# Decoder block on eight cores: scores contracted over a group's 32 rows, with one masked copy of the keys

## Chip, cores and metric

One Trainium2 chip, one program on its 8 cores, each with its own batch elements. The metric is the device time in microseconds (us) of one execution, that of the slowest core. PE is TensorE, DVE VectorE, ACT ScalarE, POOL GpSimd, SP SyncE; PEld is TensorE's loading of weights.

## What is computed

A decoder of four layers on `x` [16, 128, 128] (batch, tokens, features) and a context of the same shape, in fp32. Each layer has an attention on itself, one on the context, and a feed-forward part, each behind a layernorm and added to `x`. Attentions have 16 heads of 8 features. The core of the reference, cut:

```python
# layer 0: rotary, causal
scores = einsum('bhqd,bhkd->bhqk', q, k) / scale; attn = softmax(where(causal, scores, -inf))
# layer 0, feed-forward: a butterfly of 9 stages up, GELU, 9 stages down
# layer 1, cross: the same scores with a mask; layer 2, cross: relu on q, k and v, no mask
# layer 2, self: relative positions
AC = einsum('bhid,bhjd->bhij', q + u_bias, k)
BD = _rel_shift(einsum('bhid,hjd->bhij', q + v_bias, rp))
attn = softmax((AC + BD) * scale)
# layer 2, feed-forward: an attention of its own beside experts
# layer 3, self: geodesic
cos = einsum('bhsd,bhtd->bhst', l2norm(q), l2norm(k))
attn_score = (1 + arccos(clip(cos))) ** (-3.2)      # then normalised by its row and column sums
# layer 3, feed-forward: 8 experts of 128 -> 512 -> 128, two per token
```

## The kernel before, in words

**Tiling.** Each core has two batch elements, lanes 0 and 1, of 128 tokens by 128 features, so that one element's activation is one tile. A third, short lane (2) carries the first 8 tokens of batch 0 through layer 0, since a filter in layer 1 depends on them on every core. A lane passes through the functions `rope_attention`, `retention`, `butterfly_mlp` (layer 0), `filter_and_code`, `masked_attention`, `linear_mixture` (1), `relative_attention`, `relu_attention`, `mixture_and_attention` (2), `geodesic_attention`, `single_attention`, `mlp_mixture` (3). Every fp32 matmul leaves two records in the trace.

**Scores.** The 16 heads are handled in 4 groups `g` of 4, one PSUM bank of 512 columns per group (tile `core`, `bank(g)`). The feature axis lies on the 128 partitions, so a head has 8 rows and a group 32. To have four heads' scores out of one product, the keys are copied with a mask: `kX` holds 16 blocks of 128 columns, block h being the keys with all rows zero but those of head h. `scores` (L412 to L420) multiplies the queries `qk`, all 128 rows, by the 512 columns of its group:

```python
nc.tensor.matmul(by_head(out, PER_GROUP), qk[u][:, 0:n], masked_keys(u, g), start=mask is None, stop=True)
```

In the two masked attentions (causal in layer 0, the given mask in layer 1) a bf16 product of the mask with an identity (L418) goes into the same bank ahead of each. The copies are made on POOL by `spread_keys` (L1441 to L1447), four operations of 128x512 per element and attention, or on DVE by `mask_keys` (L811 to L814) in the geodesic attention and for lane 2. `cosines` (L433 to L438) is the same product on normalised keys. `position_scores` (L400 to L410) multiplies the queries with their bias, `qvT`, by a table of positions `rel`, which has the same 16 masked blocks for each of two halves (`later`); DVE makes that table in eight operations (L1827 in `position_table`) in the tile `stages`, once the butterfly no longer needs it.

**Behind the scores.** DVE takes the row maximum and subtracts it (L832, L833); PE transposes (L428); ACT takes the exponential (L1202); PE multiplies by the values in tiles of 32 columns, two products per pair of heads (`values_of`, L445); ACT copies (L1207), PE transposes back (L468). In `relative_attention` the position scores are taken by ACT and DVE (L1196, L840), written to a DRAM tile `shift` with rows of one length (L1642) and read with rows of another (L1654), which shifts them; DVE adds them to the scores (L852 to L854).

**Beside the elements.** In layer 0 the butterfly's matrices are built on the chip: products of stage blocks on PE (L1681), copies on ACT (L1906) and DVE (L1815), and for the last two stages elementwise products on POOL (L1490, L1493, L1571, `down_mine`, `down_others`) and DVE. A cast of the bias rows to bf16 in three parts (L1780) runs on DVE, and `lift` (L1583, L1586 on POOL, L1755 on PE) folds the positions' constants into weights of layer 3.

**The order.** Nothing is scheduled by the machine. Each engine runs generators, one for each lane and some for the side work, and a string per engine in `ORDER` says whose next step comes, digit by digit:

```python
def interleave(order, programs):
    for lane in order:
        next(programs[int(lane)])
    for program in programs:
        for _ in program:
            pass
```

For PE 3 is the butterfly's up side, 4 its down side, 5 the position table, 6 the fractal dimension, 7 `lift`, 8 the biases. SP's string has the order of the shift's writes and reads. What is left when a string ends is run lane after lane. Semaphores carry the waits; `expanded[u]` counts masked copies, and `scores` waits for one more at each group.

## Time and profile before

| | us |
|---|---|
| three runs | 343.68, 345.29, 345.56; median 345.29 |
| profiled execution, slowest core (5), span | 344.3 |
| spans of the eight cores in it | 329.2 to 344.3 |
| busy on core 5: PE, DVE, ACT, POOL | 263.6, 190.1, 120.8, 69.3 |

The page gives the profiled execution no time beside its span, from the first to the last instruction of its slowest core. An engine's busy time is the union of its instructions; shares are of the span. The granted clock is the mean of TensorE's, 1 being 2.4 GHz. A row of the groups gives a line, its engine, operation, output and inputs with their shapes, count, busy time, mean ns of one, and how long the engine stood idle ahead of it and for whom.

### The profile page before, as it was taken

How to read it: one execution, taken by the hardware profiler on the slowest of the kernel's cores; microseconds unless marked ns; L12 is line 12 of the kernel's file. 1: busy time of each engine (PE TensorE's matmuls, PEld its weight loads, DVE VectorE, ACT ScalarE, POOL GpSimd, SP SyncE). 2: the span in 40 equal slices, each digit the busy share in tenths (PEclk: the TensorE clock that was granted, in tenths of full speed). 3: DMA queues.
4: the chain of work that ended last, by engine and by line, in shares of the span. 5: the costliest groups of instructions: out<-in, count | busy, mean ns of one | idle time of the engine just before them, and what ended most of it. 6: DMA issues, size and time to landing. Idle time of an engine off the chain costs nothing.

```text
span 344.3 us, 4206 instructions; the slowest of 8 cores (329.2 to 344.3 us)
## 1 busy us (share of the span) xinstructions
PE 263.6 (77%) x1540; PEld 180.6 (52%) x1540; DVE 190.1 (55%) x533; ACT 120.8 (35%) x250; POOL 69.3 (20%) x100
## 2 busy tenths in 40 slices
PE   0899799999797789984991798896567025779995
PEld 0768488966454545533540465453222014569894
DVE  2499934456914558366531968766686525260303
ACT  1115100048571512412320243323258992324140
POOL 4861501000605010515304001440100000110000
PEclk9999855569699959996797599999786655559998
DMA  7999900000000000066058000000000000000000
GB/s 182 309 349 330 319 8 0 2 0 1 0 3 2 2 0 0 2 183 122 1 132 168 6 0 2 0 3 0 1 0 0 0 2 0 0 0 2 1 2 15
DMA packets 11318, 18.50 MB, mean 54 GB/s; under 512 B 561, under 2 KB 9793, under 8 KB 10657
## 3 DMA queue, kind: packets, MB, share of 16 engines
q1 hardware_dynamic: 11298, 18.23, 18.7%
q8 instruction: 12, 0.20, 0.2%
q14 instruction: 8, 0.07, 0.1%
HBM read 14.96 MB, written 3.28 MB: 53 GB/s over the span
## 4 chain that ended last, share of the span: by engine, by line
PE 52%; DVE 24%; ACT 9%; DMA 8%; issue 3%; SPq 2%; POOL 1%; DVEq 0%
PE core L1681 7%; PE own L575 5%; PE core L409 5%; PE core L419 4%; PE own L585 4%; DVE pT L833 4%; PE own L445 4%; DVE hs L832 3%; PE core L428 3%; PE core L1755 3%; DMA bias_rest<-in_biases 3%; DMA shift<-pT 3%; DMA sx<-shift 2%; DVE bias_bf L1780 2%; PE core L437 2%
## 5 line engine op out<-in xcount | busy, mean ns | idle before, releaser
L1438 POOL TENSOR_TENSOR rs<-mv,minus_half 128x1 f32<-128x1 f32 (+1 forms) x27 | 14.7, 551 | 180.3 <-DVE mv L769 180.3
L1445 POOL TENSOR_TENSOR kX<-qk,first 128x512 f32<-128x512 f32 x40 | 42.1, 1081 | 44.4 <-ACT qk L1173 33.3
L419 PE MATMUL core<-kX,qk 128*128 128x512 f32 (+1 forms) x88 | 45.3, 621 | 1.1 <-ACT sx L1202 0.8
L1202 ACT ACTIVATE sx<-core 128x512 f32<-128x512 f32 (+1 forms) x44 | 23.4, 560 | 45.2 <-PE core L428 41.0
L428 PE MATMUL core<-first,pT 128*128 128x128 f32 x160 | 25.3, 296 | 12.0 <-DVE pT L854 8.3
L942 DVE SCALAR_TENSOR_TENSOR x_all<-own,gate,x_all 128x128 f32<-128x128 f32 x48 | 16.7, 348 | 30.1 <-PE own L585 24.5
L428 PEld LDWEIGHTS core<-first,pT 128*128 128x128 f32 x160 | 19.8, 152 | 20.2 <-DVE pT L854 8.9
L445 PE MATMUL own<-sx,v 128*32 128x128 f32 (+1 forms) x416 | 20.3, 293 | 12.5 <-DVE v L1016 12.1
L832 DVE TENSOR_REDUCE hs<-core 128x4 f32<-128x512 f32 (+1 forms) x36 | 22.5, 624 | 10.6 <-PE core L419 10.6
L445 PEld LDWEIGHTS own<-sx,v 128*32 128x32 f32 (+1 forms) x416 | 15.0, 119 | 17.4 <-DVE v L1016 13.4
L419 PEld LDWEIGHTS core<-kX,qk 128*128 128x128 f32 (+1 forms) x88 | 16.5, 202 | 14.4 <-issue 11.6
L833 DVE TENSOR_TENSOR pT<-core,hs 128x512 f32<-128x512 f32 (+1 forms) x36 | 22.5, 625 | 0.6
L355 PE MATMUL own<-first,xn 128*128 128x128 f32 (+1 forms) x24 | 8.5, 364 | 18.4 <-DVE xn L775 10.0
L1418 ACT ACT_TABLE_LOAD x13 | 16.7, 1283 | 10.2 <-PE own L508 8.0
L575 PE MATMUL own<-xnT,later 128*128 128x128 f32 x128 | 17.6, 302 | 1.0 <-DVE x_all L942 0.8
L1161 ACT COPY xnT<-own 128x128 f32<-128x128 f32 (+1 forms) x24 | 6.0, 258 | 33.6 <-PE own L355 33.4
L575 PEld LDWEIGHTS own<-xnT,later 128*128 128x128 f32 x128 | 16.9, 213 | 1.4 <-DVE x_all L942 1.0
L409 PE MATMUL core<-stages,qvT 128*128 128x512 f32 x32 | 16.6, 656 | 1.1 <-ACT sx L1202 0.7
L355 PEld LDWEIGHTS own<-first,xn 128*128 128x128 f32 (+1 forms) x24 | 4.0, 174 | 22.9 <-DVE xn L775 9.9
L1240 ACT ACTIVATE pT<-own 128x512 f32<-128x512 f32 x16 | 9.6, 598 | 15.8 <-PE own L575 15.8
L585 PE MATMUL own<-later,pT 128*128 128x128 f32 x128 | 14.8, 275 | 0.0
L585 PEld LDWEIGHTS own<-later,pT 128*128 128x128 f32 x128 | 14.4, 191 | 0.0
(274 smaller groups left out, 480.3 us busy)
## 6 DMA issues: line engine op xcount, KB each, us to landing
later<-in_later SPq DMA_DIRECT2D x1, 2404.5 KB, 21.0
later<-in_later SPq DMA_DIRECT2D x1, 2244.0 KB, 28.1
stages<-in_stages SPq DMA_DIRECT2D x2, 1024.0 KB, 13.3
later<-in_later SPq DMA_DIRECT2D x1, 2048.0 KB, 33.2
sx<-shift SPq DMA_DIRECT2D x8, 256.0 KB, 4.6
shift<-sx SPq DMA_DIRECT2D x4, 384.0 KB, 4.5
shift<-pT SPq DMA_DIRECT2D x4, 384.0 KB, 4.3
stages<-in_stages SPq DMA_DIRECT2D x2, 512.0 KB, 9.6
```

Of the source, the lines that this page charges most:

```text
L409: nc.tensor.matmul(bank(b), qvT[u][:, later:later + SEQ], head_positions(g, later), start=True, stop=True)\
L419: nc.tensor.matmul(by_head(out, PER_GROUP), qk[u][:, 0:n], masked_keys(u, g), start=mask is None, stop=True)\
L428: last = nc.tensor.transpose(out, rows, ident)
L445: last = nc.tensor.matmul(own[u][rows:rows + 32, t * 128:t * 128 + n], v32[u][0:n, pair, 2 * b:2 * b + 2, :], sx[u][0:n, h * 128:h * 128 + ...
L575: last = nc.tensor.matmul(plane(own[u], c), field("L3_ffn_W1")[:, a:a + 128], xnT[u][:, :], start=True, stop=True)
L585: last = nc.tensor.matmul(plane(own[u], i), plane(pT[u], i * 4 + c), field("L3_ffn_W2")[:, a:a + 128], start=(c == 0), stop=(c == 3))
L832: yield from self.after(nc.vector.tensor_reduce(m, s, AX, ALU.max))
L833: nc.vector.tensor_tensor(group_heads(summed[u], g, n), s, per_head(m, n), ALU.subtract)\
L942: return nc.vector.scalar_tensor_tensor(out=self.x[u], in0=y, scalar=gate[u][:, e:e + 1], in1=self.x[u], op0=ALU.mult, op1=ALU.add)
L1202: nc.scalar.activation(group_heads(sx[u], g, n), group_heads(core, g, n), ACT.Exp, scale=HSCALE)\
L1445: nc.gpsimd.tensor_tensor(masked_keys(u, g), qk[u][:, None, 128:256].to_broadcast([128, PER_GROUP, SEQ]), rows_of_heads(g, SEQ), ALU.mult) ...
L1681: last = nc.tensor.matmul(out[:, at], plane(stage_matrices(i), c), source[:, at], start=True, stop=True)
```

## The change

The masked copy becomes compact. A constant `head_of` that had a column for each of 16 heads has four, for a head's place in its group, so one operation of 128x512 writes every group's copies at once: in the rows of group g stand that group's four masked blocks. Then the product of group g contracts over those 32 rows alone (`group_rows(g)`), queries and keys, into the same bank of 512 columns. The same holds for the cosines and for the position scores, whose table is made in two operations, not eight. `expanded` is waited for once per attention. The mask products keep all 128 rows.

The five strings of `ORDER` are written anew (`int(lane, 16)` allows more than ten generators). In the core of the diff below two of the strings are cut away to their first lines.

```diff
@@ ORDER
     "gpsimd":
-        "02144323000303011111220050000011011111010000010000111110111110000011111010101",
+        "21013410432303210210511001010110010101100101010",
     "sync":
-        "20000111101",
+        "12101010010",
...
@@ -94,7 +93,7 @@
 def interleave(order, programs):
 
     for lane in order:
-        next(programs[int(lane)])
+        next(programs[int(lane, 16)])
     for program in programs:
         for _ in program:
             pass
@@ -210,7 +209,7 @@
         stages = sb("stages", [128, 2 * INNER_STAGES * HIDDEN0])
-        rel = stages[:, 0:HEADS * REL]
+        rel = stages[:, 0:PER_GROUP * REL]
         up_mine, up_others = (sb(f"up_{n}", [128, HIDDEN0]) for n in ("mine", "others"))
         down_mine, down_others = (sb(f"down_{n}", [128, HIDDEN0]) for n in ("mine", "others"))
         minus_half = sb("minus_half", [128, 1])
@@ -247,7 +246,7 @@
         ctxT = lane_sb("ctxT", [DIM, SEQ])
         qk = lane_sb("qk", [DIM, 4 * SEQ])
         qvT = lane_sb("qvT", [DIM, SEQ + 1])
-        kX = [sb(f"kX{u}", [DIM, HEADS * TOKENS[u]]) for u in LANE_RANGE]
+        kX = [sb(f"kX{u}", [DIM, PER_GROUP * TOKENS[u]]) for u in LANE_RANGE]
         sx = lane_sb("sx", [SEQ, HEADS * SEQ])
         pT = lane_sb("pT", [SEQ, HEADS * SEQ])
         v32 = lane_sb("v32", [SEQ, HEADS // 2, 4, SLOT])
@@ -284,7 +283,7 @@
 
             per_layer = [(x_done, 1), (retained, 1), (var_ready, 3), (rstd_ready, 3), (xn_ready, 3),
                          (psum_for_act, 5), (act_for_pe, 4), (dve_for_pe, GROUPS), (psum_for_dve, GROUPS + 4),
-                         (proj_psum, 1), (v_ready, 1), (k_ready, 1), (expanded, GROUPS), (shifted_psum, GROUPS),
+                         (proj_psum, 1), (v_ready, 1), (k_ready, 1), (expanded, 1), (shifted_psum, GROUPS),
                          (probs_ready, GROUPS), (att_ready, 1), (h_psum, 1), (h_ready, 1), (kernel_ready, 1)]
             for s, n in per_layer:
                 seen.count[s[u].num] = n
@@ -323,17 +322,16 @@
             half = by_head(position[g // 2][u][:, :], HEADS // 2)
             return half[:, g % 2 * PER_GROUP:g % 2 * PER_GROUP + PER_GROUP, later * 128:later * 128 + 128]
 
-        def head_positions(g, later):
-
-            at = (later * GROUPS + g) * 512
-            return rel[:, at:at + 512]
-
-        def masked_keys(u, g):
-            return by_head(kX[u][:, :], HEADS)[:, g * PER_GROUP:g * PER_GROUP + PER_GROUP]
-
-        def rows_of_heads(g, n):
-
-            return head_of[:, g * PER_GROUP:g * PER_GROUP + PER_GROUP, None].to_broadcast([128, PER_GROUP, n])
+        def head_positions(later):
+
+            return rel[:, later * 512:later * 512 + 512]
+
+        def masked_keys(u):
+            return by_head(kX[u][:, :], PER_GROUP)
+
+        def rows_of_heads(n):
+
+            return head_of[:, :, None].to_broadcast([128, PER_GROUP, n])
 
         class TensorStages:
 
@@ -406,18 +404,20 @@
                 taken = bd_ready_late[u] if later else bd_ready[u]
                 self.take_bank(b, taken)
                 self.seen.next(taken)
-                nc.tensor.matmul(bank(b), qvT[u][:, later:later + SEQ], head_positions(g, later), start=True, stop=True)\
+                nc.tensor.matmul(bank(b), qvT[u][group_rows(g), later:later + SEQ], head_positions(later)[group_rows(g), :],
+                                 start=True, stop=True)\
                     .then_inc(bd_psum_late[u] if later else bd_psum[u], 1)
 
             def scores(self, u, g, mask=None, n=SEQ):
 
-                self.wait(expanded[u])
+                if g == 0:
+                    self.wait(expanded[u])
                 self.take_bank(g, probs_ready[u], g + 1)
                 out = bank(g)[0:n, 0:PER_GROUP * n]
                 if mask is not None:
                     nc.tensor.matmul(by_head(out, PER_GROUP), ident_bf[:, 0:n], over_four(mask, n), start=True, stop=False)
-                nc.tensor.matmul(by_head(out, PER_GROUP), qk[u][:, 0:n], masked_keys(u, g), start=mask is None, stop=True)\
-                    .then_inc(scores_psum[u], 1)
+                nc.tensor.matmul(by_head(out, PER_GROUP), qk[u][group_rows(g), 0:n], masked_keys(u)[group_rows(g)],
+                                 start=mask is None, stop=True).then_inc(scores_psum[u], 1)
 
             def transposed_scores(self, u, g, n=SEQ):
 
@@ -432,10 +432,11 @@
 
             def cosines(self, u, g):
 
-                self.wait(expanded[u])
+                if g == 0:
+                    self.wait(expanded[u])
                 self.take_bank(g, scores_taken[u], g + 1)
-                nc.tensor.matmul(by_head(bank(g), PER_GROUP), qk[u][:, 128:256], masked_keys(u, g), start=True, stop=True)\
-                    .then_inc(scores_psum[u], 1)
+                nc.tensor.matmul(by_head(bank(g), PER_GROUP), qk[u][group_rows(g), 128:256], masked_keys(u)[group_rows(g)],
+                                 start=True, stop=True).then_inc(scores_psum[u], 1)
 
             def values_of(self, u, g, n=SEQ):
 
@@ -803,23 +804,22 @@
                 nc.vector.memset(value_slots(u)[0:n, :, :, HDIM:HDIM + 1], 1.0).then_inc(slots_ready[u], 1)
                 if n == SEQ:
                     self.seen.next(k_ready[u])
-                    self.seen.next(expanded[u], GROUPS)
+                    self.seen.next(expanded[u])
                 else:
                     self.wait(k_ready[u])
                     yield from self.mask_keys(u, qk[u][:, 128:128 + n], n)
 
             def mask_keys(self, u, keys, n=SEQ):
-                for g in range(GROUPS):
-                    nc.vector.tensor_tensor(masked_keys(u, g), keys[:, None, :].to_broadcast([128, PER_GROUP, n]),
-                                            rows_of_heads(g, n), ALU.mult).then_inc(expanded[u], 1)
-                    yield
+                nc.vector.tensor_tensor(masked_keys(u), keys[:, None, :].to_broadcast([128, PER_GROUP, n]),
+                                        rows_of_heads(n), ALU.mult).then_inc(expanded[u], 1)
+                yield
 
             def keys_elsewhere(self, u):
 
                 self.seen.next(kv_psum[u])
                 self.seen.next(v_ready[u])
                 self.seen.next(k_ready[u])
-                self.seen.next(expanded[u], GROUPS)
+                self.seen.next(expanded[u])
 
             def heads_of(self, t):
                 return t.rearrange("p (h d) -> p h d", h=HEADS)
@@ -1441,10 +1441,9 @@
             def spread_keys(self, u):
 
                 self.wait(k_ready[u])
-                for g in range(GROUPS):
-                    nc.gpsimd.tensor_tensor(masked_keys(u, g), qk[u][:, None, 128:256].to_broadcast([128, PER_GROUP, SEQ]),
-                                            rows_of_heads(g, SEQ), ALU.mult).then_inc(expanded[u], 1)
-                    yield
+                nc.gpsimd.tensor_tensor(masked_keys(u), qk[u][:, None, 128:256].to_broadcast([128, PER_GROUP, SEQ]),
+                                        rows_of_heads(SEQ), ALU.mult).then_inc(expanded[u], 1)
+                yield
 
         def all_layers(s, u):
             n = TOKENS[u]
@@ -1823,12 +1822,11 @@
                     dve.wait_ge(rel_psum, 1)
                     for later in range(2):
                         table = bank(2)[:, later * SEQ:later * SEQ + SEQ]
-                        for g in range(GROUPS):
-                            last = nc.vector.tensor_tensor(by_head(head_positions(g, later), PER_GROUP),
-                                                           table[:, None, :].to_broadcast([128, PER_GROUP, SEQ]),
-                                                           rows_of_heads(g, SEQ), ALU.mult)
-                            if later == 0 or g < GROUPS - 1:
-                                yield
+                        last = nc.vector.tensor_tensor(by_head(head_positions(later), PER_GROUP),
+                                                       table[:, None, :].to_broadcast([128, PER_GROUP, SEQ]),
+                                                       rows_of_heads(SEQ), ALU.mult)
+                        if later == 0:
+                            yield
                     last.then_inc(rel_ready, 1)
                     yield
 
@@ -1985,7 +1983,7 @@
     return {
         "ident": np.eye(128),
         "causal": np.where(j <= i, 0.0, MASKED),
-        "head_of": (np.arange(DIM)[:, None] // HDIM == np.arange(HEADS)[None, :]),
+        "head_of": (np.arange(DIM)[:, None] // HDIM % PER_GROUP == np.arange(PER_GROUP)[None, :]),
         "parity": parity.T,
         "minus_later_groups": -1.0 * (np.arange(96)[:, None] // 32 > np.arange(2)[None, :]),
         "head_ones": np.ones((SCALES[-1] ** 2 // DIM, 128)),
```

What the new strings move is seen in the order of the instructions. First POOL at the front, behind the first powers of the layernorm (`rs`), in the kernel before; `lift`, `down_mine`, `down_others`, `wide_in` are side work, `kX` the masked copies of the first attention:

```order
L1438 TENSOR_TENSOR rs<-mv,minus_half 128x1
L1583 COPY lift<-first 128x128
L1586 TENSOR_SCALAR lift<-first 1x128
L1490 TENSOR_TENSOR down_mine<-wide_in,first 128x512
L1493 TENSOR_TENSOR down_others<-wide_in,first 128x256 x2
L1432 TENSOR_TENSOR ctx_sq<-ctx_all 8x128
L1571 TENSOR_TENSOR wide_in<-down_mine,down_others 128x512
L1445 TENSOR_TENSOR kX<-qk,first 128x512 x3
```

The same place in the changed kernel:

```order
L1438 TENSOR_TENSOR rs<-mv,minus_half 8x1
L1438 TENSOR_TENSOR rs<-mv,minus_half 128x1 x2
L1444 TENSOR_TENSOR kX<-qk,first 128x512
L1489 TENSOR_TENSOR down_mine<-wide_in,first 128x512
L1492 TENSOR_TENSOR down_others<-wide_in,first 128x256 x2
L1582 COPY lift<-first 128x128
L1432 TENSOR_TENSOR ctx_sq<-ctx_all 128x128
L1444 TENSOR_TENSOR kX<-qk,first 128x512
```

The first copy of keys now stands ahead of the products for the down matrices, and is one operation.

Next PE in the relative attention, before: the position products (L409) of lane 0 stand elsewhere, ahead of these; those of lane 1 are the ones shown, between transposes (L428) and weighted values (L445) of lane 0.

```order
L428 MATMUL core<-first,pT 128x128 x8
L409 MATMUL core<-stages,qvT 128x512 x2
L428 MATMUL core<-first,pT 128x128 x4
L409 MATMUL core<-stages,qvT 128x512
L428 MATMUL core<-first,pT 128x128 x4
L445 MATMUL own<-sx,v 32x128 x12
L409 MATMUL core<-stages,qvT 128x512 x3
L445 MATMUL own<-sx,v 32x128 x4
L409 MATMUL core<-stages,qvT 128x512 x2
L419 MATMUL core<-kX,qk 128x512 x2
L468 MATMUL own<-first,sx 128x128 x2
L419 MATMUL core<-kX,qk 128x512 x2
```

Changed (the position products are L407 there, the weighted values L446):

```order
L407 MATMUL core<-stages,qvT 128x512 x8
L353 MATMUL own<-first,xn 128x128
L393 MATMUL own<-xnT,later 128x128
L395 MATMUL own<-xnT,later 128x128
L378 MATMUL own<-later,xnT 128x128
L407 MATMUL core<-stages,qvT 128x512 x7
L419 MATMUL core<-kX,qk 128x512 x2
L407 MATMUL core<-stages,qvT 128x512
L419 MATMUL core<-kX,qk 128x512 x2
L383 MATMUL aside<-ctxT,later 128x128
L378 MATMUL aside<-later,ctxT 128x128
L428 MATMUL core<-first,pT 128x128 x8
```

The 16 position products of both lanes now come in one stretch, with a transpose (L353) and three projections (L378 to L395) between those of the one and of the other, and the scores of both follow.

Last PE in the attentions behind it, before:

```order
L428 MATMUL core<-first,pT 128x128 x4
L419 MATMUL core<-kX,qk 128x512
L428 MATMUL core<-first,pT 128x128 x8
L419 MATMUL core<-kX,qk 128x512 x2
L428 MATMUL core<-first,pT 128x128 x4
L445 MATMUL own<-sx,v 32x128 x16
L419 MATMUL core<-kX,qk 128x512
L468 MATMUL own<-first,sx 128x128 x2
L428 MATMUL core<-first,pT 128x128 x16
L445 MATMUL own<-sx,v 32x128 x16
```

Changed:

```order
L388 MATMUL own<-xnT,later 128x128
L419 MATMUL core<-kX,qk 128x512 x3
L353 MATMUL own<-first,xn 128x128
L419 MATMUL core<-kX,qk 128x512
L388 MATMUL own<-xnT,later 128x128
L428 MATMUL core<-first,pT 128x128 x4
L419 MATMUL core<-kX,qk 128x512
L428 MATMUL core<-first,pT 128x128 x8
L419 MATMUL core<-kX,qk 128x512
L428 MATMUL core<-first,pT 128x128 x4
L419 MATMUL core<-kX,qk 128x512
L446 MATMUL own<-sx,v 32x128 x8
```

The scores (L419) stand there in runs of 3, 1, 1, 1, 1, 1, between them the transposes of the other lane.

## Rows read from the trace of the kernel before

**Rows 1.** The cores: span of each and its mean granted clock.

```profile
core 5: 344.3 us, clock 0.808
...
core 7: 329.2 us, clock 0.855
```

**Rows 2.** Page, part 1: busy time of each engine of core 5.

```profile
PE 263.6 (77%) x1540; PEld 180.6 (52%) x1540; DVE 190.1 (55%) x533; ACT 120.8 (35%) x250; POOL 69.3 (20%) x100
```

**Rows 3.** Stretches of core 5: length, busy time of each engine, PEclk, DMA share, GB/s.

```profile
9.30:45.00 35.70, 31.31 (x248) 25.09 (x248) 29.94 (x53) 8.71 (x22) 17.69 (x19) 0.95 0.94 312
45.00:77.00 32.00, 32.00 (x141) 27.39 (x141) 14.14 (x46) 3.69 (x11) 2.19 (x4) 0.53 0.00 1
...
190.00:243.00 53.00, 45.09 (x317) 27.36 (x317) 39.16 (x104) 16.91 (x39) 10.31 (x12) 0.92 0.01 1
243.00:291.00 48.00, 21.22 (x98) 9.96 (x98) 27.72 (x69) 34.11 (x44) 0.55 (x1) 0.64 0.00 1
```

**Rows 4.** Groups by form, PE and POOL: busy us, mean ns, idle before.

```profile
L419 PE MATMUL core<-kX,qk 128*128 128x512 f32 x80 | 44.5, 664 | 1.1 <-ACT sx L1202 0.8 <-ACT qk L1180 0.4
...
L409 PE MATMUL core<-stages,qvT 128*128 128x512 f32 x32 | 16.6, 656 | 1.1 <-ACT sx L1202 0.7 <-issue 0.5
...
L437 PE MATMUL core<-kX,qk 128*128 128x512 f32 x16 | 11.5, 884 | 3.5 <-DVE kX L813 3.5
...
L1445 POOL TENSOR_TENSOR kX<-qk,first 128x512 f32<-128x512 f32 x40 | 42.1, 1081 | 44.4 <-ACT qk L1173 33.3
```

**Rows 5.** Timeline, PE: the first element's position products.

```profile
141.78 6.22 PE L409 MATMUL core<-stages,qvT 128*128 128x512 f32 x14
```

**Rows 6.** PE, products on 32 columns and on the whole array (two timelines, then the chain).

```profile
235.01 0.33 PE L445 MATMUL own<-sx,v 128*32 128x128 f32 x4
...
235.01 1.39 PE L445 MATMUL own<-sx,v 128*32 128x128 f32 x32
...
316.10 7.28 PE own L585 x64
```

**Rows 7.** Timeline, DVE and PE: key copies and products of the cosines.

```profile
249.47 1.90 DVE L813 TENSOR_TENSOR kX<-qk,first 128x512 f32<-128x512 f32 x3 [1.19 <-ACT qk L1258]
...
250.22 3.67 PE L437 MATMUL core<-kX,qk 128*128 128x512 f32 x5
```

**Rows 8.** Timeline of the front: POOL, DVE and PE.

```profile
14.31 3.02 POOL L1445 TENSOR_TENSOR kX<-qk,first 128x512 f32<-128x512 f32 x3
14.96 7.22 DVE L1780 CAST bias_bf<-bias_rest 96x896 bf16<-96x896 f32 x1 [2.10 <-DMA bias_rest<-in_biases]
...
19.91 1.41 PE L419 MATMUL core<-kX,qk 128*128 128x512 f32 x2
...
23.74 0.61 DVE L1780 CAST bias_bf<-bias_rest 96x896 bf16<-96x896 f32 x1
```

**Rows 9.** Timeline, PE: the last transpose, then the first 32-column product.

```profile
199.24 0.27 PE L428 MATMUL core<-first,pT 128*128 128x128 f32 x1
...
199.45 0.30 PE L445 MATMUL own<-sx,v 128*32 128x128 f32 x2
```

**Rows 10.** Chain of waits: the second element's shift, out and back.

```profile
178.22 5.02 DMA shift<-pT
...
183.94 4.30 DMA sx<-shift
```

**Rows 11.** Waits by engine: total us, times, longest.

```profile
DVE pT L852 <- DMA sx<-shift: 8.4, 2, 7.1
...
PE core L428 <- DVE pT L854: 8.3, 2, 8.0
```

**Rows 12.** Timeline, ACT: the first element's weighted values are taken.

```profile
285.54 0.35 ACT L1207 COPY sx<-own 128x256 f32<-128x256 f32 x1
```

**Rows 13.** Chain: the same chunk products at two clocks.

```profile
29.73 0.89 PE aside L1681 x8
...
68.36 1.71 PE core L1681 x8
```

25 lines of the change are left out of this document (12 added, 13 removed).

## The prediction

> **What bounds the kernel now.** I read the cores first. The slowest, core 5, spans 344.3 us; core 7, with the same program, 329.2, and its granted clock is higher, 0.855 against 0.808 [rows 1]. So TensorE's clock decides some 15 us here. The three timed runs have a median of 345.29, 1.0 above the profiled span. I work against the span and add that 1.0 at the end.
>
> Next the busy times [rows 2]: PE 77%, DVE 55%, ACT 35%, POOL 20%. PE leads, but no engine is full, so waits count as well as work. The table of stretches says where [rows 3]: from 9.3 to 45 us PE works 31.3 of 35.7 and DVE 29.9; from 45 to 77 PE is full at a clock of 0.53, that is mostly at 1.2 GHz; from 190 to 243 PE works 45.1 of 53 and DVE 39.2, the two taking turns in the attentions; after 243 ACT leads with 34.1 of 48.
>
> **What the change touches, in work.** There are 40 wide score products (two records each, 80 in all), 16 position products and 8 of cosines [rows 4]. Their moving side has 512 columns before and after; only the contraction shrinks from 128 rows to 32. Alone, such a product should take as long as before: at 2.4 GHz a record starts every 0.44 us (14 in 6.22 us [rows 5]), so I count 0.87 us for a product. The gain can only come from products of different groups that are in the array at the same time. The trace of before shows this for columns, not for rows: the weighted values (L445) use 32 columns each, four of their records start within 50 ns, and 32 records end within 1.39 us; products on the whole array go one by one, 64 records in 7.28 us, 0.114 each, so that 32 would take 3.6 [rows 6]. I take it that row groups overlap as column groups do. The Trainium skill (TensorE: Matmul & The Clock Gate, "Part 3: Packing small matmuls") has four K=32 tiles of 512 columns at 3.07 times the speed of one after the other. By it four products would take 1.13 us where I count 0.87; over the runs of this kernel that would make the gain about 1 us smaller. No row here shows row tiles.
>
> **Copies on POOL and DVE.** POOL makes 40 masked key copies, 42.1 us in all [rows 4]; now 10, so 32 us less. DVE loses 12 wide ones (six of keys, six of positions) of 0.63 (1.90 for three [rows 7]), 7.6 us. POOL is only 20% busy, so its saving is worth nothing by itself; what counts is who waited behind it, and that is in the terms.
>
> **Term A, the front: -6.** POOL's first key copies started at 14.31, behind the products for the down matrices, and the first wide score at 19.91. In the same place DVE's cast of the bias rows took 7.22 us, where the same cast at 23.74 took 0.61; POOL worked beside the long one nearly throughout [rows 8]. The new order puts the first copy ahead of the down products, the first scores directly behind it, and the cast behind the first softmax part, when POOL soon waits for the other element's keys. With that the first score can start at about 14.4, 5.5 us earlier, and 6.6 us of cast may go. PE had only 35.7 - 31.3 = 4.4 us idle up to 45, but busy there includes short products that stand alone, so more than 4.4 can come out. I take 6, near the first of these rows; ends 0 and 10.
>
> **Term B, position scores: -5.** Sixteen products, two in succession per row group, then the next group. Two with the same rows take turns; the last of one group and the first of the next overlap: 5 steps per batch element where there were 8. 6 x 0.87 = 5.2. The four banks must be emptied in between, which is why I go no lower. Ends 0 and -7.
>
> **Term C, unmasked scores: -5.** 24 products stand in the new order in 15 unbroken runs, of one to three. Saved: 9 x 0.87 = 7.8. Against that stands a change of tile shape: the first 32-column record begins 0.21 us behind the last full one (199.24 and 199.45 [rows 9]), where records otherwise stand 0.11 apart. So 0.1 per change, two per run, 15 runs: +3.0. Net -4.8; ends -7.8 and +3.
>
> **Term D, masked scores: +3.** In 16 products a bf16 mask product over all 128 rows stands between two scores: no overlap, and two changes of shape each, 16 x 0.2 = 3.2; ends 0 and 3.2. The skill (TensorEngine Tiling (Array Packing), "Key Properties") says that changing the tiling mode drains the engine. This speaks against the change, and the 0.21 us agrees, for columns.
>
> **Term E, cosines: -1.** For the first batch element the key copies start at 249.47 and the products at 250.22 [rows 7]. One copy in place of four and products side by side let the first logarithm start about 1 us sooner; the second element's products hide behind ACT's chain (34.1 of 48 [rows 3]), so their saving is worth 0. Ends 0 and -4.
>
> **Term F, one round trip in place of two: -7.** The relative shift goes out to memory and back, 5.02 and 4.30 us for one batch element [rows 10]. Before, the two elements did this some 30 us apart, and each time work ran out: DVE waited 8.4 us for the return, 7.1 of it once, and PE waited 8.3 for DVE behind it, 8.0 once [rows 11]. The new order does both elements' position products in a row, so the trips overlap. I let the longer gap go (7.1) and the other stay; ends 0 and -8.4. Late next is DVE, with 24 wide operations in a row for both elements.
>
> **Term G, behind the cosines: -1.5.** ACT took the first element's weighted values at 285.54 [rows 12] though PE had ended them some 6 us before; in the new order that copy stands ahead of the last table load. The end waits for the second element, which gains only that the first is out of its way: a guess between the ends 0 and -3.
>
> Four table loads go (13 to 9), at nothing: where they stood ACT had been waiting for PE. POOL's later key copies come sooner by three copies each; PE had other work there, so nothing. The last 38 us (experts) stay as they are.
>
> Sum: -6 -5 -5 +3 -1 -7 -1.5 = -22.5; 344.3 - 22.5 + 1.0 = 322.8, so **323**.
>
> **Rivals.** *Products take turns.* If row tiles of fp32 products don't overlap, B is 0 and C is +3: -6 +3 +3 -1 -7 -1.5 = -9.5, so 336. For it: no row shows row groups at once, and each product is two records on the same rows. Against: so are L445's.
>
> *The order gives nothing.* Both elements now stand in the same stage, so nothing may cover the shared round trip, and the front may stay bound by PE: A and F are 0, -9.5 again, 336. For it: PE is 88% busy in the front. Against: two gaps become one.
>
> *The clock falls (slower).* The same chunk products took 0.89 us for 8 records at 2.4 GHz and 1.71 at 1.2 [rows 13]; the clock was low from 45 to 77 although PE was full, with products of one column among the others. If products on a quarter of the array, and a PE that waits for DVE, bring it down where it was 0.92 (190 to 243 [rows 3]), 30 us of hot work cost 30 more: 323 + 30 = 353. It decides the sign from 22 us of such work on. Against it: L445, on a quarter of the array, stands in that same stretch.
>
> **How the numbers follow.** Forecast 0.62, turns 0.15, order 0.13, clock 0.10. Of the last, 0.09 is slower; with a little of the middle two, 0.05 ends within 0.5%, about what a measurement of this kernel can tell from no change; faster 0.86. The low end: A at -10, B -7, C -7.8, E -4, F -8.4, G -3 with D at +3 gives 308. The middle rivals end at 336, and 338 takes in a little of front that turns out badly. So 308 to 338.
>
> **What would show it.** Right: four score records of different groups starting within 50 ns; the position products of one element within 5 us; POOL near 37 us busy and PE under 250; the first wide score before 15 us; one wait of DVE for the shift's return, under 8 us; a clock of 0.85 or more in the attentions. Wrong: score records 0.43 us apart in runs of three; a cold stretch around the butterfly products that is longer than before; PE idle over 12 us around the shift.

## The result, and the profile after

The changed kernel takes 373.32 us (median of five runs, 373.05 to 377.17) against 345.56 for the kernel before (five runs too); the ratio is 1.084, with a 95% interval of 1.076 to 1.093. The forecast was 323 in 308 to 338: the sign was wrong, and the size by 50 us. The slow core first, and the least slow, to be read against [rows 1]:

```profile
core 3: 375.4 us, clock 0.670
...
core 7: 357.1 us, clock 0.720
```

Every core shows a lower clock, 0.670 to 0.720 where it was 0.808 to 0.856 before. The page of core 3, busy times and PE's clock in 40 slices:

```profile
PE 300.6 (80%) x1540; PEld 187.9 (50%) x1540; DVE 174.3 (46%) x518; ACT 116.4 (31%) x246; POOL 37.4 (10%) x70
...
PEclk9958559759955559555555855856956555557998
```

POOL fell from 69.3 to 37.4 us and DVE from 190.1 to 174.3, near what was forecast [rows 2]; PE rose from 263.6 to 300.6, and no product was added. Its clock stands at 5 (1.2 GHz) in most slices from 40 to 320 us. By stretches (length, busy PE, PEld, DVE, ACT, POOL, clock, DMA share, GB/s), to be read against [rows 3]:

```profile
13.60:18.00 4.40, 4.40 (x13) 1.27 (x11) 2.75 (x5) 0.59 (x1) 2.54 (x5) 1.00 1.04 367
18.00:29.00 11.00, 11.00 (x47) 8.92 (x47) 3.99 (x12) 2.56 (x5) 0.00 (x0) 0.53 1.02 345
...
104.00:141.00 37.00, 35.71 (x104) 16.19 (x103) 12.90 (x23) 6.85 (x15) 0.59 (x2) 0.50 0.00 0
151.00:206.00 55.00, 45.76 (x135) 20.68 (x136) 27.98 (x58) 11.53 (x28) 5.03 (x6) 0.50 0.42 96
```

The masked attention of layer 1 (104 to 141) has PE busy for 35.71 of 37 us, all of it at 1.2 GHz; the relative attention (151 to 206) is at 1.2 GHz throughout too. In the first attention the clock is 1.00 for the first three scores and 0.53 behind them. The groups of PE by form, to be read against [rows 4]:

```profile
L419 PE MATMUL core<-kX,qk 32*128 32x512 f32 x80 | 60.6, 994 | 3.0 <-ACT qk L1180 2.2 <-DVE pT L840 0.8
L428 PE MATMUL core<-first,pT 128*128 128x128 f32 x160 | 38.2, 405 | 3.7 <-DVE pT L854 3.7
...
L407 PE MATMUL core<-stages,qvT 32*128 32x512 f32 x32 | 17.0, 1106 | 0.8 <-issue 0.8
```

A record of a score took 994 ns on average where it took 664, and the transposes (L428), which the change did not touch, 405 where they took 296 (160 records before as well). The position products (L407) overlap and still take 17.0 us in all, 16.6 before. Single places in the timeline:

```profile
12.38 1.04 POOL L1444 TENSOR_TENSOR kX<-qk,first 128x512 f32<-128x512 f32 x1 [5.15 <-DVE qk L800]
14.03 1.12 PE L419 MATMUL core<-kX,qk 32*128 32x512 f32 x2
16.52 0.61 DVE L1779 CAST bias_bf<-bias_rest 96x896 bf16<-96x896 f32 x1
...
18.15 1.91 PE L419 MATMUL core<-kX,qk 32*128 32x512 f32 x2
...
162.50 8.32 PE L407 MATMUL core<-stages,qvT 32*128 32x512 f32 x16
...
282.93 1.93 PE L438 MATMUL core<-kX,qk 32*128 32x512 f32 x8
```

The key copy and the first score came when forecast (14.03; 19.91 before [rows 8]), and the cast took 0.61 in place of 7.22. The fourth score, at 18.15, is two records in 1.91 us where the first had 1.12: the clock had gone. Sixteen position records took 8.32 us at 1.2 GHz and the eight of the cosines 1.93, so row groups do overlap. The waits at the shift, to be read against [rows 11]:

```profile
DVE pT L852 <- DMA sx<-shift: 4.8, 2, 3.3
...
PE core L428 <- DVE pT L854: 3.7, 3, 2.3
```

### The profile page after: what moved, and what is told of

Its sections match the earlier page's. It is cut to its first block, busy times and chain, and to the rows that moved or that the text cites. A ratio compares the mean times of both kernels' runs of the same rounds, so it can differ in the third digit from the quotient of the medians.

```text
span 375.4 us, 4120 instructions; the slowest of 8 cores (357.1 to 375.4 us)
## 1 busy us (share of the span) xinstructions
PE 300.6 (80%) x1540; PEld 187.9 (50%) x1540; DVE 174.3 (46%) x518; ACT 116.4 (31%) x246; POOL 37.4 (10%) x70
## 4 chain that ended last, share of the span: by engine, by line
PE 69%; DVE 11%; ACT 10%; DMA 4%; issue 3%; SPq 2%; POOL 1%; DVEq 0%; ACTq 0%
PE core L419 14%; PE core L428 8%; PE own L446 5%; PE own L576 5%; PE core L1680 4%; PE core L407 4%; PE own L586 4%; PE aside L1680 3%; DVE x_all L942 3%; PE own L568 2%; DMA stages<-in_stages 2%; PE core L418 2%; PE core L1754 2%; DMA sx<-shift 2%; ACT L1418 1%
## 5 line engine op out<-in xcount | busy, mean ns | idle before, releaser
L419 PE MATMUL core<-kX,qk 32*128 32x512 f32 (+1 forms) x88 | 61.5, 922 | 3.0 <-ACT qk L1180 2.2
L428 PE MATMUL core<-first,pT 128*128 128x128 f32 x160 | 38.2, 405 | 3.7 <-DVE pT L854 3.7
L428 PEld LDWEIGHTS core<-first,pT 128*128 128x128 f32 x160 | 29.8, 213 | 20.1 <-issue 13.5
L446 PE MATMUL own<-sx,v 128*32 128x128 f32 (+1 forms) x416 | 26.6, 348 | 9.0 <-DVE v L1016 9.0
L446 PEld LDWEIGHTS own<-sx,v 128*32 128x32 f32 (+1 forms) x416 | 17.4, 140 | 23.1 <-issue 11.3
L419 PEld LDWEIGHTS core<-kX,qk 32*128 32x128 f32 (+1 forms) x88 | 15.4, 249 | 17.7 <-issue 8.6
L353 PE MATMUL own<-first,xn 128*128 128x128 f32 (+1 forms) x24 | 9.0, 386 | 16.1 <-DMA first<-in_first 8.1
L576 PE MATMUL own<-xnT,later 128*128 128x128 f32 x128 | 18.9, 316 | 1.5 <-DVE x_all L942 0.8
L1444 POOL TENSOR_TENSOR kX<-qk,first 128x512 f32<-128x512 f32 x10 | 10.4, 1039 | 77.8 <-ACT qk L1173 58.3
L353 PEld LDWEIGHTS own<-first,xn 128*128 128x128 f32 (+1 forms) x24 | 4.3, 183 | 27.4 <-DVE xn L776 10.8
L407 PE MATMUL core<-stages,qvT 32*128 32x512 f32 x32 | 17.0, 1106 | 0.8 <-issue 0.8
L1207 ACT COPY sx<-own 128x256 f32<-128x256 f32 (+1 forms) x13 | 4.6, 354 | 31.3 <-PE own L446 31.3
```

Of the source, the lines that this page charges most:

```text
L407: nc.tensor.matmul(bank(b), qvT[u][group_rows(g), later:later + SEQ], head_positions(later)[group_rows(g), :], start=True, stop=True)\
L419: nc.tensor.matmul(by_head(out, PER_GROUP), qk[u][group_rows(g), 0:n], masked_keys(u)[group_rows(g)], start=mask is None, stop=True).then_ ...
L428: last = nc.tensor.transpose(out, rows, ident)
L446: last = nc.tensor.matmul(own[u][rows:rows + 32, t * 128:t * 128 + n], v32[u][0:n, pair, 2 * b:2 * b + 2, :], sx[u][0:n, h * 128:h * 128 + ...
L576: last = nc.tensor.matmul(plane(own[u], c), field("L3_ffn_W1")[:, a:a + 128], xnT[u][:, :], start=True, stop=True)
```

## Experiments

**What lowers the clock.** Theory "clock": products over 32 rows do. Rivals: the new order, or the changes of shape by themselves. Four kernels cross order and arithmetic. `e1_all_rows` is the changed kernel with

```diff
-nc.tensor.matmul(..., qk[u][group_rows(g), 0:n], masked_keys(u)[group_rows(g)],
+nc.tensor.matmul(..., qk[u][:, 0:n], masked_keys(u),
```

and the same for positions and cosines.

> The changed kernel, with all its products of scores, cosines and positions over all 128 rows of the compact copy instead of a group's 32, in the same order with the same waits. It sums over four groups and so leaves the separation of the groups out; the work of every other instruction is the same. Theory 'clock': the fall of TensorE's clock (mean 0.67 to 0.72 on the eight cores, 0.81 to 0.86 before) comes from products that hold a quarter of the array's rows. Then the mean clock is back at 0.80 or more and the time is 323, as predicted, plus what the overlap had given (5 + 5 + 1) less the changes of shape (3): 331, in 325 to 342. Rival 'order': the new order itself leaves TensorE waiting and so cold. Then the clock stays under 0.74 and the time over 360. Rival 'shape changes': the changes between 32 and 128 rows cost the time by themselves; the time falls by the 16 x 0.3 = 5 us that they cost in the masked attentions and the clock stays under 0.74.

Measured: 334.99 us, 0.968 of the kernel before (0.952 to 0.983). Its slowest core and its scores:

```profile
core 6: 331.8 us, clock 0.833
```

```profile
L419 PE MATMUL core<-kX,qk 128*128 128x512 f32 x80 | 43.6, 647 | 3.4 <-ACT qk L1180 2.9 <-ACT sx L1202 0.5
```

The instructions, their order and their waits are those of the changed kernel; only the rows differ, and 38.3 us and the clock (0.833 to 0.859) are back. "Order" expected over 360 and falls, and so does "shape changes", which expected 5 us. The sums over four groups are of no use as scores, so e1 is a measurement and no version to keep.

`e2_new_order_wide` puts the arithmetic of before under the new strings (four copies in one step of `spread_keys`, four table operations in one of `position_table`).

> The strings of the changed kernel with the arithmetic of the kernel before: 16 masked blocks made by four operations, products over 128 rows. It computes the whole reference. 'Clock': within some us of e1_all_rows, 0 to 8 above it since POOL makes four copies in place of one and the position table takes eight operations; clock 0.80 or more; so 330 to 345. 'Order': over 360. If it is also below the kernel before, the new order is worth its difference by itself, and the compact copies with their 32 rows are what lost the time.

344.02, ratio 0.997 (0.992 to 1.002), clock 0.823 to 0.854. A column of its masked blocks has eight values that are not zero, as in the change, and the clock is up: the cause is the rows that a product takes, not the zeros in them. `e3_old_order_compact` is the reverse: the old strings, with empty steps where copies are saved.

> The strings of the kernel before with the arithmetic of the changed kernel: one compact copy, products over 32 rows, the table of positions in two operations. It computes the whole reference. 'Clock': the clock falls to under 0.75 on the cores and the time is over the kernel before, 355 to 375, although POOL and DVE have less to do. 'Order': the clock stays near 0.82 and the time is 335 to 346.

383.84, ratio 1.111 (1.094 to 1.128), clock 0.706 to 0.744: slower than the change itself and than I expected (355 to 375). Its clock is no lower than the change's, and why it takes 10 us longer stays open. The fourth corner, `e5_old_order_all_rows`, is e3 with the edit of e1.

> The strings of the kernel before, one compact copy, every product over all 128 rows of it (it leaves the separation of the groups out). The fourth corner beside the kernel before (old order, wide copies), e1_all_rows (new order, compact) and e2_new_order_wide (new order, wide), all at 128 rows. Theory 'the saved copies are what the new order lives on': the new order gains nothing with wide copies (ratio 0.997) and 9 us more with the compact one, since its first scores stand directly behind the copy; the old order hides most of the copies, so here 340 to 346, clock 0.80 or more. Rival 'the copies are worth the same in either order': 9 to 10 below the kernel before, 335 to 338. And 'clock': against e3_old_order_compact, which differs in the rows alone, some 40 us less.

337.02, ratio 0.977 (0.966 to 0.988). So, medians in us:

| | wide copies, 128 rows | compact copy, 128 rows | compact copy, 32 rows |
|---|---|---|---|
| old order | 345.6 to 346.8 (before) | 337.0 (e5) | 383.8 (e3) |
| new order | 344.0 (e2) | 335.0 (e1) | 373.3 (the change) |

The rows cost 38 to 47, the compact copy gives 9 to 10 in either order, and the order gives some 2 at 128 rows (with wide copies the interval, 0.992 to 1.002, takes in nothing). My theory on the copies ("the old order hides them") fell; the rival, the same worth in both, held.

**Single or side by side.** `e6_masked_all_rows` takes the rows away from the masked scores alone (`rows = group_rows(g) if mask is None else slice(0, 128)`).

> The changed kernel, with the scores of the two masked attentions alone over all 128 rows of the compact copy (16 of its 40 score products; it leaves the separation of the groups out there); unmasked scores, positions and cosines stay over 32 rows. 'Clock', with the single product as its cause: layers 0 and 1 keep 2.4 GHz as in e1_all_rows and the relative and relu attentions, whose products stand in runs of one to three, still fall: a time about half way, 343 to 360. If only products that stand alone lower the clock and those side by side do not, it is near e1_all_rows, under 343. 'Order': over 360.

348.97, ratio 1.010 (0.995 to 1.026), clock 0.714 to 0.758: the masked scores, 16 of 40, account for 24 of the 38 us. The unmasked ones, in runs of one to three, lose clock too: on core 1 it is 0.59 from 151 to 190 us and 0.63 from 190 to 243, where e1's slowest core has 0.87 and 0.90.

`e7_rows_alone` measures the cost by itself, behind the end of the changed kernel:

```diff
+for i in range(24):    # L1773, one group; L1776 goes round four, L1779 round two
+    nc.tensor.matmul(bank(0), ident[group_rows(0), :], w1[group_rows(0), 0:512], start=True, stop=True)
+a_all_rows()           # L1769: 24 products over 128 rows
```

> The changed kernel, and behind its end, on PE alone, stretches of fp32 products of 512 columns on constant data, each between two stretches of 24 products over all 128 rows: 24 over one group's 32 rows; 96 going round the four groups; 48 going round two groups; 16 pairs of a bf16 mask product over 128 rows and an fp32 product over 32; 16 pairs with both over 128; 24 products over 128 rows with 32 output rows (a quarter of the columns). It adds work and takes none away. 'Clock is the share of the array': the single 32-row stretch falls to 1.2 GHz (records 0.85 apart), the four groups side by side run at 2.4 GHz with a record starting every 0.11 us or so, two groups fall or hang between, the mask pairs over 32 rows fall, those over 128 do not; a quarter of the columns alone falls as a quarter of the rows does. Rival 'any product over 32 rows': four groups side by side fall too. Rival 'shape changes': the mask pairs fall and the single 32-row stretch does not. And the price of a pair at 2.4 GHz: 1.37 us with 32 rows against 1.07 with 128.

Its timeline on PE (two records per fp32 product), and its clocks (the column behind POOL) in three of them:

```profile
397.35 35.88 PE L1773 MATMUL core<-later,first 32*128 32x512 f32 x48
...
455.86 20.88 PE L1776 MATMUL core<-later,first 32*128 32x512 f32 x192
...
497.47 20.87 PE L1779 MATMUL core<-later,first 32*128 32x512 f32 x96
...
540.33 0.39 PE L1783 MATMUL core<-causal_bf,ident_bf 128*128 128x512 bf16 x1
540.65 1.12 PE L1784 MATMUL core<-later,first 32*128 32x512 f32 x2
541.71 0.39 PE L1783 MATMUL core<-causal_bf,ident_bf 128*128 128x512 bf16 x1
...
543.81 2.07 PE L1784 MATMUL core<-later,first 32*128 32x512 f32 x2
...
600.08 0.38 PE L1788 MATMUL core<-causal_bf,ident_bf 128*128 128x512 bf16 x1
600.30 1.02 PE L1789 MATMUL core<-later,first 128*128 128x512 f32 x2
601.16 0.38 PE L1788 MATMUL core<-causal_bf,ident_bf 128*128 128x512 bf16 x1
...
636.89 20.79 PE L1792 MATMUL core<-later,first 128*32 128x512 f32 x48
```

```profile
400.00:432.00 32.00, 32.00 (x42) 12.45 (x41) 0.00 (x0) 0.00 (x0) 0.00 (x0) 0.55 0.00 0
456.00:476.00 20.00, 20.00 (x188) 9.60 (x192) 0.00 (x0) 0.00 (x0) 0.00 (x0) 1.00 0.01 2
544.00:576.00 32.00, 32.00 (x38) 7.52 (x38) 0.00 (x0) 0.00 (x0) 0.00 (x0) 0.50 0.00 1
```

One group at a time, with PE busy throughout and no change of shape at all, falls to 1.2 GHz (48 records in 35.88 us). It writes one bank throughout, but so does the quarter of the columns (L1792) below, which keeps 2.4 GHz. Four groups in turn run 192 records in 20.88 us, 0.109 each, at full clock; two groups 96 in 20.87, 0.217 each, at 2.4 GHz too, where I expected them to fall or hang between. Pairs of a 128-row mask and a 32-row product start 1.38 us apart while the clock is high and are at 1.2 GHz from the fourth pair on; with 128 rows they start 1.08 apart and stay at 2.4. A quarter of the columns alone (L1792, 48 records in 20.79) stays at 2.4 GHz as well, against my expectation. Four row groups side by side are 4.0 times as fast as one product after the other (0.431 against 0.109). The Trainium skill (TensorE: Matmul & The Clock Gate, "Part 3: Packing small matmuls") has 3.07 for it; in this stretch the measurement is higher.

`e11_back_up` asks what the clock does behind such a stretch: three times 24 products of one group, and directly behind them another pattern.

> The changed kernel and behind its end, on PE alone, stretches between 24 products over all 128 rows: first 24 over one group (which lowers the clock) and directly behind them 64 going round two groups; the same with 128 round four groups; the same with 96 round three groups; then 48 in sets of four of one group; then 48 sets of three transposes and one product over 32 rows, as in the relu attention. Question: what brings the clock back up. In the changed kernel it was low through both elements' positions, two groups at a time, though two groups held it in e7_rows_alone. Theory: what holds the clock does not all raise it: behind the single group two groups stay at 1.2 GHz, four come back within some us as 128 rows do. Rival: two groups raise it as well, and the positions of the changed kernel stayed low for their waits. The last stretch tells whether a single product over 32 rows among transposes is enough to lower the clock: half of its time is spent in it.

```profile
392.03 34.97 PE L1773 MATMUL core<-later,first 32*128 32x512 f32 x47
...
426.96 55.50 PE L1778 MATMUL core<-later,first 32*128 32x512 f32 x127
...
540.56 29.88 PE L1782 MATMUL core<-later,first 32*128 32x512 f32 x253
...
627.27 30.90 PE L1786 MATMUL core<-later,first 32*128 32x512 f32 x190
...
723.74 1.12 PE L1795 MATMUL core<-later,first 32*128 32x512 f32 x2
...
733.63 2.07 PE L1795 MATMUL core<-later,first 32*128 32x512 f32 x2
```

Behind the single group (L1773), two groups stay slow for the whole stretch, 127 records in 55.50 us, 0.44 each where e7 had 0.217; four groups (253 in 29.88) and three (190 in 30.90) come back within it. So in both runs two groups kept the level that they found. The changed kernel's positions agree. On core 3 the clock had come back (0.99 from 141 to 151 us, PE busy 6.8 of the 10) and fell at 151 without a product over 32 rows ahead of it since 141; the positions began at 162.50 at 1.2 GHz and stayed there. In e1 they began low too (0.50 from 132 to 138 on core 6), and with 128 rows the clock was at 1.00 from 141 on. So there the 32 rows cost the return of the clock, not its fall. Two groups in alternating sets of four products, begun at 2.4 GHz, kept it too (96 records in 23.79 us). The last stretch: one product over 32 rows behind three transposes goes from 1.12 to 2.07 by the fifth such set and stays there; the same sets with 128 rows were not run.

**Half the rows.** `e15_half_rows` has eight masked blocks and 64 rows (`half_rows(g)`), two key copies; `e16_half_alone` measures 64 rows by themselves.

> The changed kernel with half steps: the copy has eight masked blocks (two operations per attention in place of one or four), group g contracts over the 64 rows of its half, and the position table takes four operations. It computes the whole reference. If a product over half the rows holds the clock where it is high, as two groups side by side did in e7_rows_alone, the mean clock is 0.79 or more and the time between e1_all_rows (335) and e2_new_order_wide (344): 337 to 343, below the kernel before. If a half does not hold it beside waits and changes of shape, 350 or more. If a single half-row product counts as a quarter does: 365 or more.

> The changed kernel and behind its end, on PE alone, between stretches of 24 products over all 128 rows: 36 products over 64 rows; 24 over 32 rows and directly behind them 48 over 64 rows; 24 pairs of a mask over 128 rows and a product over 64; 24 over 32 rows and behind them 16 such pairs; 8 sets of four masks and then four products over 32 rows of the four groups. As two groups side by side: 64 rows hold 2.4 GHz when it is there and do not bring it back from 1.2. The pairs with 64 rows hold it, and bring it back. The sets of four masks and four groups hold it, at some 1.9 us per set at 2.4 GHz where four pairs over 32 rows took 5.5.

e15: 356.74, ratio 1.022 (1.011 to 1.033): a miss for the case that half the rows hold the clock (337 to 343), and in the case "350 or more". The slowest core of its profile and the fastest:

```profile
core 0: 354.6 us, clock 0.763
...
core 5: 334.2 us, clock 0.815
```

e16, the 64-row product with the clock high (L1777), and the same behind 24 single 32-row products (L1781):

```profile
L1781 PE MATMUL core<-later,first 64*128 64x512 f32 x96 | 82.3, 1059 | 0.0
...
L1777 PE MATMUL core<-later,first 64*128 64x512 f32 x72 | 31.2, 590 | 0.0
```

A record takes 590 ns on average with the clock high and 1059 with it low (they start 0.43 and 0.86 us apart), to the end of each stretch: half the rows kept either level. Pairs of a mask and a 64-row product did the same: 24 pairs begun at 2.4 GHz start 1.38 us apart to the end, and 16 behind the single 32-row products start 2.54 apart for 41 us and do not come back, where I expected that they would. Sets of four masks and four groups start 2.04 us apart and stay at 2.4 GHz. In e15, on cores 1, 5 and 7 the scores of the masked attention of layer 1 began with the clock up and kept it (1.12 us each), on the other five they began low and stayed so (2.07).

**Side by side in the kernel.** `e17_masks_first` issues the masks of a run first, then its products:

```diff
+for i in range(g, last):
+    self.take_bank(i, probs_ready[u], i + 1)
+    nc.tensor.matmul(..., ident_bf[:, 0:n], over_four(mask, n), start=True, stop=False)
+for i in range(g, last):
+    self.score(u, i, n, False)
```

> The changed kernel, with one thing moved on PE: where several groups' masked scores stand behind one another in its order, their masks come first and then their products over 32 rows side by side (a set of four in the first attention, sets of two in most of the others, some still alone). It computes the whole reference. In e16_half_alone a set of four took 2.04 us at 2.4 GHz and held it, where four pairs in turn take 5.5. Theory 'rows in use': the first attention runs hot through, 3 us less there and its fall at 18 us gone or later; the sets of two in the second masked attention do not bring a low clock back, but half as many microseconds are spent in it: 355 to 368 in all. Rival 'changes of shape': the number of changes falls from two per product to two per set, and the clock stays up: under 350.

356.71, ratio 1.030 (1.023 to 1.037): 16.6 us less than the change, within the range of "rows in use". Its first attention on PE, four masks and four scores (eight records), 2.1 us from 15.34 to 17.44 at 2.4 GHz where the change took 6.0 from the first score at 14.03 to the end of the fourth at 20.06:

```profile
15.34 1.03 PE L428 MATMUL core<-causal_bf,ident_bf 128*128 128x512 bf16 x4
16.30 1.14 PE L435 MATMUL core<-kX,qk 32*128 32x512 f32 x8
```

**Versions that compute everything.** `e12_positions_cosines_32`: the kernel before with the change's table, positions and cosines, scores as before. `e14_positions_cosines_all_rows`: the same over 128 rows, which leaves the separation of the groups out there and serves as a measurement. `e13_new_order_positions_32`: e12 under the new strings; `e18_order_and_positions` repeats e13. `e9_masked_queries`: one key copy, 128 rows, queries in four zero-padded blocks.

> The kernel before, its strings and its wide copies for the scores kept, with three things of the change alone: the position table made compact in two operations, the keys' copy of the cosines compact in one, and the products of positions and cosines over 32 rows. It computes the whole reference. These are the products that stand side by side: two at a time for the positions, four for the cosines. In e7_rows_alone two and four groups side by side held 2.4 GHz, one did not. 'Clock is lost by single 32-row products': the mean clock stays over 0.80 and the time falls: positions 2 x 2.6, table some 3, cosines 1 to 2: 8 to 9 less than the kernel before, 336 to 340. Rival 'any product over 32 rows lowers the clock in this kernel': 350 or more, with 1.2 GHz from the positions on.

> As e12_positions_cosines_32, but positions and cosines over all 128 rows of the compact copies (it leaves the separation of the groups out there). It splits the gain: kernel before less this one is the value of the six position operations and six key operations saved on DVE (3 to 5 us, so 341 to 343); this one less e12 is the value of the products side by side (4 to 6 us); this one less e5_old_order_all_rows (337.0) is the value of the 30 copies saved on POOL (4 to 6 us), which the prediction counted at nothing.

> The same as e12_positions_cosines_32 with the strings of the changed kernel (e2_new_order_wide with compact positions and cosines over 32 rows). The new strings were worth 2 to 3 us in both pairs measured so far, so 334 to 338 if the clock holds; in the changed kernel the clock was already low where its positions begin, because of the layer before.

> The kernel of e13_new_order_positions_32 again, in five rounds, since it had the lowest median of those that compute the whole reference (343.34) and no interval: wide copies and 128 rows for the scores, compact positions and cosines over 32 rows, the new order. Expected 0.99 of the kernel before, 341 to 345.

> The changed kernel with the whole reference kept and no product over 32 rows: the keys stay in the one compact copy, and the queries are written, by four operations on 32 rows each in place of one on 128, into four blocks of 128 columns that are zero elsewhere, so that block g against the compact copy gives group g's scores over all 128 rows. The position table is the wide one again (eight operations). 'Clock': e1_all_rows plus three short ACT operations per taking of queries (3 x 0.25 x 8, part of it on the path) and six table operations on DVE (3.8 us, part of it covered): 336 to 342, clock 0.82 or more, faster than the kernel before by 1 to 3%. 'Order': over 345.

e12: 350.48, ratio 1.020 (1.010 to 1.029). e14: 347.24, 1.005 (1.000 to 1.009). Both are misses: the twelve DVE operations are worth nothing, and the 32 rows cost 3. In e12 fourteen position records took 6.00 us on the slowest core (core 3), and less on core 4, where the clock was up (two lines):

```profile
142.66 6.00 PE L414 MATMUL core<-stages,qvT 32*128 32x512 f32 x14
```

```profile
125.73 3.03 PE L414 MATMUL core<-stages,qvT 32*128 32x512 f32 x12
129.00 1.12 PE L414 MATMUL core<-stages,qvT 32*128 32x512 f32 x2 [0.23 <-DVE sx L846]
```

Before it was 6.22 [rows 5]. On the slowest core the clock fell in this stretch (0.89 from 141 to 144 us, 0.50 behind); on core 4 it was 1.00 and the fourteen took 4.4 us, with one wait of 0.23 for a bank. So the overlap gives 1.8 us here and the fall of the clock takes it away. In e7 two groups side by side kept 2.4 GHz; here, in pairs of one group after the other, they kept it on core 4 and lost it on core 3. What decides that stays open. e14 less e5, the same order and rows, is 10.2 us: the 30 POOL copies (and lane 2's small masked copies on DVE).

e13 took 343.34, a miss (334 to 338 expected), and the same kernel as e18 341.59, ratio 0.985 (0.977 to 0.993): faster than both kernels, by 0.7 to 2.3% of the kernel before, with a clock of 0.782 to 0.799, in the order where both elements' positions stand together. e9: 352.22, ratio 1.014 (1.006 to 1.022), a miss by 10 us although its clock is 0.80 to 0.84. Its queries cost 40 short ACT operations, 16 of them of 361 ns (the rest in eights of 357, 267 and 256)

```profile
L1195 ACT ACTIVATE qX<-own,later 32x128 f32<-32x128 f32 x16 | 5.8, 361 | 1.6 <-PE own L400 1.2
```

where four take the place of one, on the path ahead of each attention; and it has the wide table again. Thirty more of them, three quarters of each kind, are 9.6 us of ACT's time, against the 17 over e1; how much of it lies on the path, and the rest, is not settled.

**What the copies cost.** DVE's cast of the bias rows and its cross products (L1502 and L1495 are `up_others`) in e14, then in e5:

```profile
14.35 3.02 POOL L1454 TENSOR_TENSOR kX<-qk,first 128x512 f32<-128x512 f32 x3
14.83 7.39 DVE L1789 CAST bias_bf<-bias_rest 96x896 bf16<-96x896 f32 x1 [1.92 <-DMA bias_rest<-in_biases]
...
35.02 2.43 DVE L1502 TENSOR_TENSOR up_others<-w_up,first 128x256 f32<-128x256 f32 x2
```

```profile
14.31 1.03 POOL L1446 TENSOR_TENSOR kX<-qk,first 128x512 f32<-128x512 f32 x1
...
15.56 2.40 DVE L1782 CAST bias_bf<-bias_rest 96x896 bf16<-96x896 f32 x1 [2.70 <-DMA bias_rest<-in_biases]
...
35.65 0.95 DVE L1495 TENSOR_TENSOR up_others<-w_up,first 128x256 f32<-128x256 f32 x2
```

With three copies fewer around it the cast takes 2.40 in place of 7.39, and the later products 0.95 in place of 2.43. DVE is busy 8.5 us less in all (182.8 and 174.3 up to 345 us). But that is not yet the 10 us of time. Up to 40 us the two slowest cores are 0.7 us apart (a score starts at 39.55 in e14 and at 38.82 in e5); the first score of layer 1 starts at 71.75 and 63.66. Between them lies the butterfly, with PE full, in e14 and then in e5:

```profile
45.00:77.00 32.00, 32.00 (x138) 27.27 (x138) 13.99 (x46) 3.43 (x11) 2.19 (x4) 0.52 0.00 1
```

```profile
45.00:77.00 32.00, 31.82 (x179) 26.52 (x179) 15.36 (x54) 10.22 (x21) 2.97 (x6) 0.68 0.00 1
```

In e14 PE works 1.54 us of the three from 37 to 40 and 2.26 of the next three, and the clock is at 0.50 from 43 us to beyond 76; in e5 PE is full there and the clock is low from 49 to 67. On cores that keep 2.4 GHz through this stretch (core 4 of e14, core 0 of e5) the same score starts at 57.16 and 54.79, 2.4 apart. So the saved copies are worth some 2 us by themselves, and most of the rest is a shorter cold stretch. PE's short waits stand ahead of the fall on core 1 of e14, but core 4 has like ones and keeps its clock; what decides it isn't shown.

## Why the prediction was wrong, by its own steps

**The clock (rival, 0.10).** This is where it failed. The sum counts every product over 32 rows at 0.87 us and every other product at its old speed, so the fall of the clock is in it at nothing; measured, it was 38.3 us (the change less e1), and a score record took 994 ns where e1's took 647. The mechanism was named as a rival, but weighed with the wrong evidence. The reason against it was that L445, "on a quarter of the array", stands in a stretch at 0.92. That is a quarter of the columns, and four at a time; in e7 a quarter of the columns alone stayed at 2.4 GHz where a quarter of the rows alone fell. The price was "30 us of hot work", against the 38.3. The rival gave 353 and the kernel took 373, since 353 started from a forecast with gains that were not there: 8 of the 20 us are the price, 8 what the overlap had in the sum, and 4 what is left between order and copies.

**"Four score records of different groups side by side."** Right as a mechanism, of little use here. A set of four is 1.14 us in e17 where I counted 0.87, and 4.0 times as fast as in turn in e7. But the order had runs of one in most places, and those lose the clock. *Term B* (-5): 16 records in 8.32 us are 4.16 at full clock, near the 5 steps counted, but the clock was low. At full clock, in e12, 14 records took 4.4. *Term C* (-4.8): with the clock at 0.98 a run of three took 1.13 us (six records at 210.88), where three in turn take 2.6, so the overlap came as said; with the clock low a run of two took 2.83 (four records at 248.52), more than the 1.88 of two in turn before (at 150.75). Of the signs named, POOL at 37.4 us and the first score at 14.03 came; PE under 250 us (300.6) and a clock of 0.85 in the attentions (0.50 to 0.62 from 104 to 141 and from 151 to 243) did not.

**Term D** (+3): 0.2 us per masked product; measured 1.38 - 1.08 = 0.30, so 4.8 at 2.4 GHz. The Trainium skill (TensorEngine Tiling (Array Packing), "Key Properties") says that a change of tiling mode drains the engine. The trace agrees, with these 0.30 us for the two changes of a pair. As a cause of 28 us it is small, and e7's single group falls without a change of shape.

**The order, A, F and G** (-14.5 together). Measured with 128 rows, some 2 us, with wide copies as with compact ones, and not clear of nothing with the wide ones. Term A's events came as said, and gave at most the idle time that PE had: in e2 it works 34.85 of the 35.70 us of the front,

```profile
9.30:45.00 35.70, 34.85 (x320) 26.88 (x321) 22.86 (x55) 10.83 (x29) 18.39 (x21) 1.00 0.94 317
```

where it worked 31.31 [rows 3], so 3.5 us and not 6. The rival "the order gives nothing" (0.13), with PE as the front's bound, was nearer. In F two waits of DVE became shorter, 4.8 us in all with 3.3 the longest, where [rows 11] had 8.4 and 7.1; I had let 7.1 go. The chain of the changed kernel holds one return of the shift, 5.89 us, where there were two trips of four transfers. G is within its ends: from the first cosine product to the last weighted values 36.7 us (282.93 to 319.67), 38.0 before.

**Copies** (0). Wrong the other way: 10.2 us by e14 and e5, 9.0 by e1 and e2. I asked only who waits behind POOL. The copies slow DVE beside them, which I had read in [rows 8] and booked to the order alone; and by e14 and e5 most of their price is a longer stretch at 1.2 GHz around the butterfly, which I had taken as fixed.

**Term E** (-1) was right in kind: eight records in 1.93 us even at 1.2 GHz. Cosines and positions over 32 rows together lost 3 in the old order (e12 less e14).

At 128 rows the sum would have been 331, and e1 took 335: near, but by two errors that cancel, 12 us too much for the order and 9 too little for the copies. What stays open: the rest of e9, why the old order is 10 us slower at 32 rows, and why the same stretch keeps the clock on one core and loses it on another (e12, e14, e15).

## What to carry to other kernels

A product over fewer rows costs the same time alone, and in this kernel it cost the clock for what stood behind it, although TensorE was busy; before cutting a contraction to 32 rows, measure such products alone and read the granted clock beside the busy time. Row groups paid in unbroken runs of three or four, with the masks ahead of the run (2.04 us a set in place of 5.5). And an engine with idle time is not free: what runs beside DVE on POOL tripled the time of one cast, and the saved copies shortened a cold stretch of TensorE.

## What the runs showed of the hardware

- With TensorE busy throughout, 32 rows alone fall to 1.2 GHz (48 records in 35.88 us, e7), and 32 columns alone do not (48 in 20.79).
- Some patterns keep the level they find. Two groups going round, and one product over 64 rows, stayed at 2.4 GHz (0.217 and 0.43 us a record) and stayed at 1.2 (0.44 and 0.86; e7, e11, e16). Three or four groups going round came back to 2.4 GHz within their stretch (e11).
- Row groups of fp32 products overlap fully, 0.109 us a record for four; a 32-row product between bf16 products over 128 rows costs 0.30 us more than one over 128 rows there (e7).
- ACT takes as long for 32 rows of 128 columns as for 128 rows: 361 ns in e9 with a bias, 0.36 us for the 128x128 form in e12.
